# x + LN(x) formed by ScalarE, tile by tile, in place of two GpSimd passes

### Which function is being tuned?

```python
deg = maximum(segment_sum(ones, dst, 6250), 1.0)
h = layernorm(x)                       # no gain, no shift
# first graph layer
agg = segment_sum(edge_weight[:, None] * h[src], dst, 6250)
y = agg + eps_weight * h
y = relu(batchnorm(y @ w1.T, gamma1, beta1))
y = (y @ w2.T) * deg ** -0.5
y = relu(batchnorm(y, gamma_h, beta_h)) + h
x = x + y                              # = (x + h) + relu(...)
# then: expert feed-forward, attention graph layer, slice attention
```

### What does the change do?

The two GpSimd passes and their wait are gone. ScalarE forms XH * rs1 + nmr in one activation for each tile, tile n right behind the copies of the columns of unit n, for units 0 to 48; its loop over the units is cut accordingly, and it waits for rs1_ready ahead of the first unit. h_added is now raised once for each tile, and VectorE waits for 49.

```diff
--- before.py
+++ after.py
@@ -563,11 +563,6 @@
             over(pool, UNITS, 4, gather)
 
 
-            pool.wait_ge(rs1_ready, 1)
-
-            for op, c in ((ALU.mult, rs1), (ALU.add, nmr)):
-                step(nc.gpsimd.tensor_tensor(XH[:, :, :], XH[:, :, :], c[:, :].rearrange("p (t a) -> p t a", a=1).broadcast_to((P, T, D)), op))
-            pool.sem_inc(h_added, 1)
 
 
             pool.wait_ge(chosen, 1)
@@ -824,7 +819,7 @@
             batchnorm(1, KC * (CHUNKS + 1))
 
 
-            dve.wait_ge(h_added, 1)
+            dve.wait_ge(h_added, T)
 
             def residual(t, j, i):
                 dve.wait_ge(r_turned, t + 1)
@@ -1282,7 +1277,26 @@
                 nc.scalar.activation(IDXU[:, o], SRCT[:, c], ACT.Copy).then_inc(act_step, 1)
                 act.wait_ge(act_step, (n + 1) * 3)
                 act.sem_inc(idx_ready, 1)
-            over(act, UNITS, 4, columns)
+
+            def add_h(t):
+                xh = XH[:, ds(t, 1), :]
+                nc.scalar.activation(xh, xh, ACT.Identity, bias=nmr[:, ds(t, 1)], scale=rs1[:, ds(t, 1)]).then_inc(h_added, 1)
+
+            def columns_and_h(n, j, i):
+                columns(n, j, i)
+                add_h(n)
+            act.wait_ge(rs1_ready, 1)
+            for n in range(4):
+                columns_and_h(n, n, 0)
+            with act.Fori(1, T // 4) as i:
+                for j in range(4):
+                    columns_and_h(i * 4 + j, j, i)
+            columns_and_h(T - 1, 0, T // 4)
+            for j in range(1, 4):
+                columns(T - 1 + j, j, T // 4)
+            with act.Fori(T // 4 + 1, UNITS // 4) as i:
+                for j in range(4):
+                    columns(i * 4 + j, j, i)
 
             act.wait_ge(degmax, 1)
             nc.scalar.sqrt(YD[:, :, 2, :], YD[:, :, 2, :]).then_inc(degsqrt, 1)
```

### What does the profiler show before the change?

One profiled execution on the slowest core, in us unless ns is written; L12 is line 12 of the kernel. 1 busy time (PEld: TensorE's weight loads), 2 busy tenths in 40 slices (PEclk: granted clock), 3 DMA queues, 4 the chain that ended last, 5 costly groups with the idle time before them and its releaser, 6 DMA issues.

```text
span 5477.9 us, 88539 instructions
## 1 busy us (share of the span) xinstructions
PE 3725.4 (68%) x19908; PEld 2900.4 (53%) x19909; DVE 3355.9 (61%) x10791; ACT 1016.2 (19%) x4225; POOL 3659.8 (67%) x3744
## 2 busy tenths in 40 slices
PE   4666666666666666579985666666666667666598
PEld 3555556555555555236664454555455545445356
DVE  5555555555555555873346666666666666666774
ACT  2000000000000000241132222222222222222132
POOL 4777777777777777303337777777777777777550
PEclk8777787788778888779997767777767677777798
DMA  5333333333333333000015555555555555555001
GB/s 161 103 103 104 104 103 103 103 103 103 103 103 104 104 104 104 11 15 1 0 43 155 152 152 154 153 152 153 152 152 152 152 152 153 152 152 143 13 0 47
DMA packets 227673, 585.48 MB, mean 107 GB/s; under 512 B 64755, under 2 KB 92901, under 8 KB 227470
## 3 DMA queue, kind: packets, MB, share of 16 engines
q0 software_dynamic: 161456, 444.68, 29.0%
q1 hardware_dynamic: 66014, 138.99, 7.8%
HBM read 563.17 MB, written 20.26 MB: 107 GB/s over the span
## 4 chain that ended last, share of the span: by engine, by line
POOL 34%; PE 27%; issue 22%; DVE 8%; DMA 5%; DVEq 2%; ACT 1%; POOLq 1%; SPq 0%; ACTq 0%
POOL G L623 17%; PE PB L1513 12%; POOL A L623 9%; POOL G L561 7%; DMA G<-hTab,IDX 4%; PE PB L1590 3%; PE PB L1603 3%; DVE A L757 2%; DVE S L755 2%; PE PB L1790 2%; PE PB L1715 2%; PE PB L1722 2%; DVEq L413 1%; PE PB L1516 1%; DVE A L767 1%
## 5 line engine op out<-in xcount | busy, mean ns | idle before, releaser
L561 POOL DMA_INDIRECT G<-hTab,IDX x1664 | 1598.4, 961 | 547.4 <-issue 431.3
L1513 PE MATMUL PB<-S,G 128*128 128x128 f32 x6656 | 1273.9, 353 | 817.5 <-DVE A L757 319.7
L1513 PEld LDWEIGHTS PB<-S,G 128*128 128x128 f32 x6656 | 1117.6, 254 | 907.3 <-issue 451.6
L623 POOL DMA_INDIRECT G<-zTab,IDX x1112 | 1103.8, 993 | 406.5 <-issue 405.6
L767 DVE TENSOR_TENSOR A<-A,PB 128x384 f32 x832 | 457.9, 550 | 697.5 <-PE PB L1516 696.0
L1683 PE MATMUL PB<-A,w 128*128 128x260 f32 x1664 | 628.4, 515 | 346.7 <-DVE w L1097 339.6
L1683 PE MATMUL PB<-A,S 128*128 128x260 f32 x1664 | 696.3, 586 | 205.3 <-DVE A L1102 202.6
L755 DVE TENSOR_SCALAR S<-iota,DLS,WS 128x128 f32<-128x128 f32 x1664 | 630.2, 379 | 183.9 <-issue 93.0
L623 POOL DMA_INDIRECT A<-zTab,IDX x552 | 567.2, 1027 | 168.3 <-issue 167.3
L1683 PEld LDWEIGHTS PB<-A,S 128*128 128x128 f32 x1664 | 467.8, 297 | 327.6 <-issue 226.3
L1683 PEld LDWEIGHTS PB<-A,w 128*128 128x128 f32 x1664 | 394.5, 252 | 461.0 <-DVE w L1097 359.9
(11 more groups left out here) (329 smaller groups left out, 4194.8 us busy)
## 6 DMA issues: line engine op xcount, KB each, us to landing
A<-dlTab SPq DMA_DIRECT2D x208, 512.0 KB
G<-hTab,IDX POOLq DMA_INDIRECT x1664, 2.8
G<-zTab,IDX POOLq DMA_INDIRECT x1112
A<-zTab,IDX POOLq DMA_INDIRECT x552
zTab<-G SPq DMA_DIRECT2D x49, 130.0 KB, 2.1
hTab<-G SPq DMA_DIRECT2D x49, 128.0 KB, 1.7
XH<-in_x_dram SPq DMA_DIRECT2D x3, 2048.0 KB, 16.2
out_dram<-XH SPq DMA_DIRECT2D x48, 128.0 KB
```

Of the source, the lines that this page charges most:

```text
L561: pool.indirect_dma_start(GU[:, j * NU + s, :], None, hTab, bass.IndirectOffsetOnAxis(ap=IDXU[:, j * NU + s:j * NU + s + 1], axis=0)).then ...
L623: pool.indirect_dma_start(ROWS2[j % 3][:, s, :], None, zTab, bass.IndirectOffsetOnAxis(ap=IDX[:, j % 3, s:s + 1], axis=0)).then_inc(rows2_ ...
L1513: nc.tensor.matmul(PB[g][:, k * P:(k + 1) * P], GU[:, j * NU + g * SUB + b, k * P:(k + 1) * P], S[:, g, b, :], start=(b == 0), stop=(b == ...
```

### How long did it take before?

| what | value |
|---|---|
| time, median of 3 runs | 5467.19 us (5466.6 to 5470.65) |
| profiled execution | span 5477.9 us, beside 5467.19 us as the median of the timed runs |
| TensorE busy | 3725.4 us (68%) |
| VectorE busy | 3355.9 us (61%) |
| ScalarE busy | 1016.2 us (19%) |
| GpSimd busy | 3659.8 us (67%) |
| chain that ended last, by engine | GpSimd 34%, TensorE 27%, issue 22%, VectorE 8%, DMA 5% |

### What happened to the run time?

The kernel now needs 0.7% less time.

| | before | after |
|---|---|---|
| median of 4 runs each | 5467.65 us (5466.6 to 5470.65) | 5431.45 us (5429.25 to 5433.44) |
| ratio | | 0.993, 95% interval 0.9916 to 0.9944 |

The kernel is 36.2 us faster; the interval of the ratio is 31 to 46 us. The profiled execution after took 5433.44 us, with a span of 5431.1 us. The span of the one before, 5477.9 us, lies above its timed runs, so the two spans are not subtracted here; pieces of a few tens of us around the change are.

The account below looks back on a forecast made before the run. It took the standstill at the first gather's end to lie on the path that sets the end: 5467.2 - 41.1 (removed) + 0.5 (additions) + 1.5 (clock) = 5428.1 us; predicted 5428 us, range 5419 to 5439.

Parts of the forecast that it names:

- the 2.0 us that the prediction gave back: Two costs set against the saving: 0.5 us for ScalarE's 49 activations and 1.5 us for a lower clock afterwards.
- The two engines hold each other up: End of first gather: VectorE's one-hots (20.66, 21.14 us) and GpSimd's passes (21.14, 21.19 us) delay one another.
- Removed: 41.1 us on the path: End of first gather: both long one-hots shrink to 0.34 us, saving 20.66 + 21.14 - 2 x 0.34 = 41.1 us.
- Added: 49 additions in idle time, 0.5 us: First 49 of 416 units: ScalarE activations of 0.47 us fit in 4.4 us idle a unit; cost 0.5 us.
- Given back: 1.5 us by a lower clock in the linear stage: Linear stage after the gather: without the standstill the granted clock may drop a tenth, losing 2.2 us, 1.5 taken.
- The way to a slower kernel: First gather: additions delay the next indices 4.4 us a unit, 215 us more, about 5641 us; slower given 0.03.

### Why was the prediction right, and which term was off?

The prediction was 5428 us, 39 us less than before; measured were 36 us, and 40 us in a second set of runs. The mechanism was right in the main. That the total came so close is in part luck: the time removed was put 2.3 us too high, and the 2.0 us that the prediction gave back did not show, so that the two misses nearly cancel.

**The cause.** The change makes the kernel faster because a pass of GpSimd over XH held VectorE's one-hot instructions at the end of the first gather. Before, two tensor_scalar of 128x128 stood 20.66 and 21.14 us beside passes of 21.14 and 21.19 us; after, they take 0.34 us, and the stretch from the last gather's issue to the end of VectorE's gather work fell from 48.8 to 10.1 us. With one of the two passes left out the kernel took 5450.18 us against 5471.67 before, halfway, with one long one-hot in place of two. With both passes kept where they were, and the one-hots of the last four units reading their row of numbers from PSUM, no one-hot was held and the stretch was 9.7 us. With both passes kept but started after VectorE had left the gather, the kernel took 5431.3 us, as fast as the changed one at 5431.69. So GpSimd's 42 us of work cost nothing by themselves; they cost time through what VectorE did meanwhile, each held one-hot lasting as long as the pass beside it.

The Trainium skill, "SBUF — State Buffer", section "Who interferes with whom", says that VectorE has one pair of SBUF ports of its own and shares another with GpSimd, that a copy, cast or tensor_scalar running in a two-port mode takes the shared pair, and that whoever comes second is blocked for the whole instruction. The rows here agree with it: the float32 tensor_scalar held for 21 us, the same operation out of PSUM at 0.40 us, a tensor_tensor with one input in PSUM at 0.56 us, and, the other way round, GpSimd's pass 3 us longer behind VectorE's maximum of 3.49 us. Two things they leave open. No trace shows the mode in which an instruction ran. And with one pass left out, the held one-hot's record begins at 2198.75, 0.21 us ahead of the pass's (2198.96), so which of the two came first can't be read there.

**"The two engines hold each other up."** Only VectorE was held at the end of the gather. The passes took 21.14 and 21.19 us there, and 21.13 us each where they were started later, beside instructions that they did not hold.

**"Removed: 41.1 us on the path,"** the lengths of the two held one-hots added up. This term was off in size: 38.8 us. The standstill began while the last rows were still on their way. After the change TensorE starts the last unit 5.4 us after the last gather is issued (2203.7 against 2198.3), having waited 2.73 us for the rows. Before, the rows would have been there at about 2202.4 + 5.4 = 2207.8 us, and TensorE restarted at 2246.2: 38.4 us, not the 41.10 that the row showed as its wait. The kernel with one pass left out shows the same: there the stretch from the last gather's issue to the end of VectorE's gather work was 28.0 us, so the first pass taken away is worth 20.8 us (48.8 to 28.0) and the other 17.9 (28.0 to 10.1). The idle time in front of an instruction is what the named releaser took, not what is won without it; the next releaser in line, here a DMA, keeps its part.

**"Added: 49 additions in idle time, 0.5 us."** Right in kind. They took 0.60 us each, not the 0.47 read from another 128x256 activation, and ScalarE still idles 3.5 us a unit. With the additions left out the kernel took 5435.22 us against 5431.69 with them, no faster. The Trainium skill, "ScalarE: Activation LUTs", section "What ACT_TABLE_LOAD costs", gives 186 ns and 0.833 ns an element, and about 93 ns more for each per-row operand. For 256 elements and two such operands that makes an estimate of 0.59 us, and the measured 0.60 us agrees. The 0.47 us was that of an activation with one such operand, which also read PSUM and not SBUF.

**"Given back: 1.5 us by a lower clock in the linear stage."** This did not come. The granted clock was 1.00 in the same 20 us of the stage, before and after, and the stage up to the residual took 114.6 us before and 113.5 after. It took 115.0, 114.6 and 114.3 us in the changed kernel's second trace, with the additions left out and with the passes started later, so a term of this size does not show. In the first 10 us of the stage the clock went the other way, 0.80 before (2252 to 2262) and 1.00 after (2208.4 to 2219); but with the additions left out it was 0.79 there without any standstill, so the standstill is not shown to be the reason.

**The way to a slower kernel,** additions that hold up the next indices and cost 215 us, did not occur on ScalarE. Something like it did where GpSimd got the same work tile by tile: its two operations a tile held up the next gathers themselves, and the kernel took 5540.41 us, 73 us slower than before. So the spreading over tiles was not what won the time; a free engine, or another moment, was.

The misses in size lie below what the times can resolve: 31 to 46 us for the gain. Only the traces of the stretch separate 38.8 from 41.1.

### What carries over to other kernels?

A VectorE instruction that is sixty times as long as its siblings, and as long as what GpSimd runs beside it, is being held; look at what VectorE does under every long GpSimd operation, even one whose result nobody waits for. Three cures freed the one-hots here: give the work to an engine with idle time (ScalarE, 5431.69 us), move it beside instructions that aren't held (5431.3 us), or change the held instruction's source to PSUM. The third only passed the hold on to the next tensor_scalar out of SBUF, the maximum, which took 15.73 us instead of 3.49, and what it is worth in the total stays open. Cutting the work into tiles on the engine that issues the gathers is no cure (5540.41 us). And price a standstill by the second-last releaser, not by its length.

### What did the runs show of the hardware that was not expected?

Three things.

The reciprocal in SBUF (128x384, float32) took 2.54 us beside GpSimd's passes started later, and 2.54 us in the kernel before, where GpSimd was idle, so not every VectorE instruction with one source and its output in SBUF is held.

An instruction from float32 to bf16 is held too. In the kernel with GpSimd's additions by tile, the one-hot with bf16 output took 0.64 and 0.63 us beside GpSimd's two operations, against 0.28 us a little earlier. GpSimd's first operation there began 0.05 us behind a one-hot and took 0.76 us, against 0.62 us a unit later, so it seems to have been held as well. The timeline of VectorE and GpSimd:

```profile
202.15 0.28 DVE L771 TENSOR_SCALAR A<-iota,DLS 128x128 bf16<-128x128 f32 x1
...
202.81 0.34 DVE L769 TENSOR_SCALAR S<-iota,DLS,WS 128x128 f32<-128x128 f32 x1
202.86 0.76 POOL L567 TENSOR_TENSOR XH<-XH,rs  x1
203.06 0.64 DVE L771 TENSOR_SCALAR A<-iota,DLS 128x128 bf16<-128x128 f32 x1
203.62 0.33 DVE L769 TENSOR_SCALAR S<-iota,DLS,WS 128x128 f32<-128x128 f32 x1
203.78 0.65 POOL L567 TENSOR_TENSOR XH<-XH,nmr  x1 [0.16 <-POOL XH L567]
203.88 0.63 DVE L771 TENSOR_SCALAR A<-iota,DLS 128x128 bf16<-128x128 f32 x1
```

With the one-hots out of PSUM the second gather, which the edit leaves alone, took 2150.7 us (2854.8 to 5005.5) against 2174.0 after the change (2840.7 to 5014.7), and 2171.9 to 2176.9 in the traces of all the other kernels. What differs most in VectorE's groups is its idle time with no releaser in front of one of its one-hots. Groups of VectorE from 3500 to 4300 us, of the changed kernel and of that one:

```profile
L1092 DVE TENSOR_SCALAR S<-iota,DLS 128x128 f32<-128x128 f32 x304 | 84.5, 331 | 108.0 <-issue 106.6 <-ACT DLS L1409 1.4
```
```profile
L1100 DVE TENSOR_SCALAR S<-iota,DLS 128x128 f32<-128x128 f32 x308 | 79.8, 305 | 64.8 <-issue 49.3 <-ACT DLS L1398 14.3 <-PE PB L1686 1.3
```

106.6 us of "issue" against 49.3; VectorE's wait for gathered rows grew meanwhile from 128.6 to 174.3 us. The edit put one more body of four units in front of this loop in VectorE's instruction stream, so where the loop lies might matter; no run tried this, and the cause stays open.
